# The end of a mixture-of-experts kernel: adding two partial sums by transfers in DRAM instead of in SBUF

**Profiler page.** How to read it: one execution, slowest core, us unless ns; L and a number is a source line. 1 busy time by engine, 2 the same in 40 slices (tenths; PEclk the granted TensorE clock), 3 DMA queues, 4 the chain that set the end, 5 groups by cost and what they waited for, 6 DMA issues and landing times.

```text
span 430.1 us, 7963 instructions
## 1 busy us (share of the span) xinstructions
PE 366.0 (85%) x1837; PEld 301.1 (70%) x1837; DVE 356.8 (83%) x743; ACT 283.4 (66%) x452; POOL 203.7 (47%) x357
## 2 busy tenths in 40 slices
PE   3899899999999999672599999999999999998000
PEld 3687787888888887451478888888888888886000
DVE  3999888999999978767489999999999999996042
ACT  3627247566656655445289999999999999995000
POOL 6322235566666655543725445545445567433100
PEclk9899999999999999785599999999999999999655
DMA  7993977267332111111379999999999999983599
GB/s 271 315 254 95 327 221 237 62 227 234 99 101 75 50 52 47 54 40 39 71 277 300 377 369 363 351 357 388 367 365 392 378 311 380 379 262 53 120 422 350
DMA packets 30554, 101.44 MB, mean 236 GB/s; under 512 B 6731, under 2 KB 7371, under 8 KB 25776
## 3 DMA queue, kind: packets, MB, share of 16 engines
q1 hardware_dynamic: 23552, 90.68, 57.4%
q0 software_dynamic: 6240, 10.10, 11.6%
q10 hardware_dynamic: 720, 0.21, 0.2%
HBM read 88.40 MB, written 18.28 MB: 248 GB/s over the span
## 4 chain that ended last, share of the span: by engine, by line
PE 44%; DMA 5%; DVE 2%; issue 1%; ACT 1%; SPq 1%; POOLq 0%; ACTq 0%; DVEq 0%
PE bank L1703 25%; PE bank L1727 12%; PE bank L1687 4%; DMA ring<-odd_sums 3%; PE bank L1712 2%; DMA sums<-xt,row_idx 1%; DMA small<-token_rows,slot_row 1%; SPq L501 1%; PE bank L1550 0%; DVE ring L1477 0%; ACT m_all L895 0%; DVE hot_lo L1155 0%; DVE attn L1056 0%; ACT id_lo L812 0%; DVE x L1392 0%
## 5 line engine op out<-in xcount | busy, mean ns | idle before, releaser
L1416 DVE TENSOR_TENSOR w_lo<-ring,w_hi 128x1024 fp32r<-128x1024 f32 x38 | 46.3, 1217 | 2.7 <-DMA small<-token_rows,slot_row 2.7
L1421 DVE TENSOR_TENSOR w_lo<-ring,w_hi 128x1024 fp32r<-128x1024 f32 x37 | 45.1, 1218 | 0.0
L1416 DVE TENSOR_TENSOR m_all<-ring,m_all 128x1024 fp32r<-128x1024 f32 x36 | 43.8, 1216 | 0.0
L1703 PE MATMUL bank<-m_all,late 128*128 128x512 f32 x144 | 41.4, 408 | 0.4 <-ACT m_all L895 0.2
L895 ACT CAST w_hi<-ring 128x1024 fp32r<-128x1024 f32 x38 | 40.1, 1056 | 0.0
L901 ACT CAST w_hi<-ring 128x1024 fp32r<-128x1024 f32 x37 | 39.4, 1064 | 0.0
L895 ACT CAST m_all<-ring 128x1024 fp32r<-128x1024 f32 x36 | 38.0, 1057 | 0.2 <-issue 0.2
L640 POOL DMA_INDIRECT small<-token_rows,slot_row x24 | 26.7, 1111 | 10.7 <-issue 10.7
L1703 PEld LDWEIGHTS bank<-m_all,late 128*128 128x128 f32 x144 | 25.8, 190 | 6.1 <-ACT m_all L895 1.2
L1539 PE MATMUL bank<-m_all,late 128*128 128x512 f32 x96 | 27.1, 427 | 0.7 <-ACT late L738 0.7
L1727 PE MATMUL bank<-w_hi,late 128*128 128x512 f32 x74 | 26.2, 434 | 1.1 <-ACT late L913 1.1
(11 more groups left out here) (267 smaller groups left out, 1055.7 us busy)
## 6 DMA issues: line engine op xcount, KB each, us to landing
ring<-in_L_ffn_w_gate_up_dram SPq DMA_DIRECT2D x37, 1024.0 KB, 7.7
ring<-in_L_ffn_w_down_dram SPq DMA_DIRECT2D x37, 512.0 KB, 9.0
xt<-in_x_dram SPq DMA_DIRECT2D x53, 64.0 KB
sums<-h SPq DMA_DIRECT2D x12, 256.0 KB, 2.1
odd_sums<-h SPq DMA_DIRECT2D x12, 256.0 KB, 3.3
token_rows<-xf SPq DMA_DIRECT2D x11, 272.0 KB, 2.1
ring<-sums SPq DMA_DIRECT2D x4, 736.0 KB, 8.1
ring<-odd_sums SPq DMA_DIRECT2D x4, 736.0 KB, 9.4
```

What stands on the lines that cost most here:

```text
L1416: dve.tensor_tensor(wgu_lo[u][:, half, :], wgu[w][:, half, :], wgu_hi[u][:, half, :], ALU.subtract).then_inc(wgu_lo_ready, 1)
L1421: dve.tensor_tensor(wdn_lo[u], wdn[w], wdn_hi[u], ALU.subtract).then_inc(wdn_lo_ready, 1)
L1703: last = pe.matmul(p_gu[u][:, :], (xeT_lo if part == 1 else xeT)[u][:, k, :], (wgu_lo if part == 2 else wgu_hi)[u][:, k, :], start=(part = ...
```

**Old kernel.**

| | before |
|---|---|
| median of 3 runs | 430.88 us (430.74 to 431.45) |
| the profiled execution's own time | 431.84 us, span 430.1 us |
| PE busy | 366.0 us (85%) |
| DVE busy | 356.8 us (83%) |
| POOL busy | 203.7 us (47%) |
| ring<-sums, ring<-odd_sums | 4 + 4 transfers of 736 KB |
| last expert result on ACT | ends at 398.9 us |
| last DVE add | 422.69 to 424.38 us |

**Reference program.**

```python
h = _L0_tok_ref(x, W, b, g1, b1, g2, b2)                    # patches, norm, matmul, norm
h = h + _L0_attn_ref(_layernorm(h), ...)
h = h + _L0_ffn_ref(_layernorm(h), w_cls, bias, w_gate_up, w_down)
# _L0_ffn_ref: top 8 of 64 by softmax score, 32 of them real experts
gu = einsum('ech,ehf->ecf', buf, w_gate_up); g, u = split(gu, 2)
y = einsum('eci,eih->ech', silu(g) * u, w_down)             # E 32, I 256, H 512
out = einsum('tk,tkh->th', w_r, y_of_each_token) * (1 + w_z.sum(-1))
```

**Change tried.** POOL no longer signals SP when all blocks have been added. It issues four plain transfers itself, from `odd_sums` to `sums`, both in DRAM, which add to their destination. SP waits for each of them and copies that part of `sums` to the output, from DRAM to DRAM. The loads to SBUF and the four DVE additions are gone. POOL reads the two block counts ahead of both waits instead of one by one. Each part is still 128 pieces of 5,888 bytes, 23,552 bytes apart.

```diff
@@ SP
-            sp.wait_ge(all_added[0], 1)
-            sp.wait_ge(all_added[1], 1)
             for c in range(PARTS):
-                for u in range(2):
-                    sp.dma_start(part[u][c], flat_sums[u][:, c * PART:(c + 1) * PART]).then_inc(part_loaded[c], 16)
-            for c in range(PARTS):
-                sp.wait_ge(part_added, c + 1)
-                sp.dma_start(out_d[:, c * PART:(c + 1) * PART], part[0][c]).then_inc(out_stored, 16)
+                sp.wait_ge(part_added[c], 16)
+                sp.dma_start(out_d[:, c * PART:(c + 1) * PART], flat_sums[0][:, c * PART:(c + 1) * PART]).then_inc(out_stored, 16)
             sp.wait_ge(out_stored, 16 * PARTS)
@@ POOL
+            blocks = [pool.value_load(over_list[0:1, E + RING + 2 + u:E + RING + 3 + u], min_val=0, max_val=E // 2) for u in range(2)]
             for u in range(2):
-                odd_even = pool.value_load(over_list[0:1, E + RING + 2 + u:E + RING + 3 + u], min_val=0, max_val=E // 2)
-                pool.wait_ge(scattered[u], (odd_even + E // 2) * 16)
+                pool.wait_ge(scattered[u], (blocks[u] + E // 2) * 16)
                 stand(pool)
-                pool.sem_inc(all_added[u], 1)
+            for c in range(PARTS):
+                pool.dma_start(flat_sums[0][:, c * PART:(c + 1) * PART], flat_sums[1][:, c * PART:(c + 1) * PART],
+                               accum_op=ALU.add).then_inc(part_added[c], 16)
@@ DVE
-            for c in range(PARTS):
-                dve.wait_ge(part_loaded[c], 32)
-                dve.tensor_tensor(part[0][c], part[0][c], part[1][c], ALU.add).then_inc(part_added, 1)
```

More of the change, by code:

```diff
@@ L251, in audio_tower @@
         flat_sums = [z[0:T, :].rearrange("t d -> (t d)").rearrange("(p n) -> p n", p=P) for z in (acc_d, odd_d)]
-        part = [[flat[:, (u * PARTS + c) * PART:(u * PARTS + c + 1) * PART] for c in range(PARTS)] for u in range(2)]
         YRING = 4
@@ L270, in audio_tower @@
         out_stored, odd_zeroed = sem("out_stored"), sem("odd_zeroed")
-        part_loaded, part_added = [sem(f"part_loaded{c}") for c in range(PARTS)], sem("part_added")
+        part_added = [sem(f"part_added{c}") for c in range(PARTS)]
         stood = sem("stood")
@@ L306, in audio_tower @@
         silu_done, act_ready, act_transposed, actT_copied = sem("silu_done"), sem("act_ready"), sem("act_transposed"), sem("actT_copied")
-        down_done, y_ready, scattered, all_added = sem("down_done"), sem("y_ready"), [sem(f"scattered{u}") for u in range(2)], [sem(f"all_added{u}") for u in range(2)]
+        down_done, y_ready, scattered = sem("down_done"), sem("y_ready"), [sem(f"scattered{u}") for u in range(2)]
         def stand(eng):
```

**Predicted.** The DMA engines alone were taken to bind the end: 1.5 us start, 18.4 adds (13.5 at best), 7.4 copies and 2.5 end, 29.8 us (24.9 to 29.8) against 25.9. Forecast 434.5 us, 8 in 10 between 427 and 444.

**Outcome.** The kernel needs nearly the same time, 0.35% more.

| | before | after |
|---|---|---|
| median | 430.74 us (430.22 to 431.45, 6 runs) | 432.54 us (432.27 to 433.42, 6 runs) |
| ratio to before | | 1.0035 (95% interval 1.002 to 1.0051) |
| profiled execution, its span | 431.84 us, 430.1 us | 433.42 us, 431.7 us |
| last indirect add starts on POOL | 399.80 us | 399.10 us |
| from there to the end of the span | 30.3 us | 32.6 us |

The change made the kernel slower by 0.35%: 1.5 us by the ratio, 1.8 us by the medians. The forecast was 434.5 us (427 to 444): the side was right, but 3.8 us were forecast where 1.8 were measured. Each profiled execution was about 1 us slower than its kernel's median (1.1 us before, 0.9 us after; the one after was the slowest of its six).

The account below looks back on a forecast made before the run.

Parts of the forecast that it names:

- the side: Whole kernel: slower than before by over 0.2%, chance 0.70; within 0.2%, 0.08; faster by over 0.2%, 0.22.
- The end is bound by the DMA engines: After the last expert result, 25.9 us: DMA engines alone bind; DVE's adds hide behind them, but for the last, 1.69 us.
- The price of the adds: POOL's adding transfers, 2.94 MB: 18.4 us at 160 GB/s for sixteen engines, 13.5 us at 218 GB/s.
- The fast side, 426 us: Adding packets mostly fixed cost, about 0.3 us each: adds take 9.6 us, end near 426 us; faster had chance 0.22.
- The copies at the loads' rate, 7.4 us: Output copies from DRAM, 2.94 MB: 7.4 us at the loads' rate, maybe slower as they read DRAM too.
- The start, 1.5 us: After the last indirect add lands: 1.5 us until POOL's first transfer moves data.
- The end, 2.5 us: Close of the kernel: 2.5 us for the last landing, SP's wait and the last completion.

**Why the prediction was wrong in size and right in its side.**

The main cause of the measured outcome: an adding transfer takes the DMA engines as long as the two loads that it replaces, so that taking out 5.9 MB of loads gained nothing. An adding packet of 5,888 bytes took an engine 0.460 us and a plain one 0.225; the adds were 15.3 us of work for sixteen engines and the loads had been 15.6. With plain copies in place of the adds (the output then lacks the sum) the kernel took 428.2 us, 0.7% less than the kernel before, where the changed one took 0.35% more.

The 1.5 to 1.8 us lost are smaller terms, told apart only in one profiled execution of each kernel: first data 0.4 us later, 0.5 us more work, and 1.2 us more in which engines stand empty. The last is nearly all at the end of the data, where one packet took 1.92 us and a second engine was late. That execution was 0.9 us slower than the median of its kernel, so part of it may be chance.

**The end is bound by the DMA engines: right.** They were 102 to 104% busy in the middle of it before and after, and the vector engine's additions, which the change removed, had been hidden but for the last one.

**The price of the adds: wrong, and this is the step that failed.** The prediction put them at 18.4 us, from 160 GB/s over a 4.5 us stretch with the last of the indirect adds of 2 KB rows. That stretch holds slow packets, up to 0.56 us (203 ns in the mean, 178 in the median), and 2 KB rows go a little slower for each byte (11.5 GB/s for an engine by the median, against 12.8 for 5,888 bytes). Measured were 15.3 us, and 213 GB/s when the adds ran alone. The better estimate stood in the same rows, the busy slices at about 218 GB/s, which the prediction carried only as its lower bound of 13.5 us; the point forecast sat at the top of its own sum of 24.9 to 29.8 us.

In the prediction's terms the changed kernel's end took 2.4 us to the first data, 15.3 of adds, 8.0 of copies and 2.3 for the rest, 28.0 us in all, where 1.5, 18.4, 7.4 and 2.5 had been forecast, 29.8. The adds are 3.1 us too dear; the start and the copies, 0.9 and 0.6 us too cheap, hid half of it. With 15.3 in place of 18.4 alone the sum comes to 26.7 us against 25.9 before, and the forecast to 431.5 us. The side would have held by 0.8 us only, so its clear margin was in part luck.

**The fast side, 426 us by an adding packet with mostly a fixed cost: wrong.** With packets of half the size the kernel took the same time (ratio to the kernel before 1.0034 beside 1.0035), and such a packet took 242 ns in place of 460. It is paid by the byte. With plain copies in place of the adds, in the same queue, a packet took 234 ns (median), so it is the adding that is paid. The page "DMA: Bandwidth & Descriptors" of the Trainium skill, in its section "SDMA does more than copy", calls an add on the DMA engines an elementwise reduce of two streams; it gives no rate for it. Two streams, twice the time would fit the 0.460 us; that the destination's bytes are what costs the second half was not tested by itself.

**The copies at the loads' rate, 7.4 us: nearly.** They took 8.0, where the stores had taken 7.2. Beside adds a copy's packet took 238 ns; with only copies running it took anything from 225 ns (418 to 424 GB/s for 2 to 4 us) to 330, in means of 2 us. In the kernel with plain copies in place of the adds both kinds of transfer took 285 to 292 ns in the mean, which is why it gained only 4.5 of the 7.5 us that the packets' prices promised. What makes some of them slow stays open: the kernel before copied out from DRAM in place of SBUF (its output then lacks a part of the sum) took the same time (ratio 1.0006, 0.9993 to 1.002).

**The start, 1.5 us: too short.** From the landing to the first data it was 2.4 us, 0.4 more than by the SP queue.

**The end, 2.5 us: right in size, 2.3, but not for its reasons.** The prediction thought only of landings and hand-overs, and missed the order of the queue. Before, all loads stood ahead of all stores in one queue, so the last part landed early and stores of other parts filled the wait for its addition. Moved to two queues, engines take from both in turn (207 packets of one and 206 of the other in 8 us), and the last part lands late. This costs time with no adding transfer at all. With the stores issued by ACT, and nothing else changed, the kernel before took 1.0 us more (ratio 1.0023, 1.001 to 1.0036); with the loads issued by POOL it took 2.3 us more, 0.7 of them a later start. Both had 1.4 us in which no data moved, ahead of the last store.

In the changed kernel the last add's data ended 21.05 us after the last indirect add's, where it came at 18.0 with the copies behind the adds in one queue. But there the copies of other parts filled most of the wait: the dip ahead of the last copy is worth 0.2 us. How much of its 1.5 to 1.8 us the two queues cost isn't shown. With one queue the last data came 1.3 us earlier, and 1.7 with three of the four copies in it; most of that difference lies in the two late engines of the changed kernel's one profile. Five other profiles with adds or plain copies in POOL's queue, two of them with both queues mixed, had 0.5 to 0.9 us of empty engines in the last 2.5 us, where this one had 1.8.

The page "DMA: Bandwidth & Descriptors" of the Trainium skill, in its section "Issuing engines are not separate DMA queues", says that DMAs from several engines interleave on the same 16 DMA engines and that issuing from several saves only sequencer time. The interleaving agrees with the 207 to 206; the kernel with ACT's stores adds that it can cost, where the transfers depend on each other.

**What stays open.** Neither is it shown that one queue would win any time back: with POOL issuing all the copies, and with POOL issuing three of them, the kernel took 0.78% and 0.63% more than before, since POOL's closing drain set the end, 3.2 and 2.5 us after the SP queue was done. What made one packet of the last copy take 1.92 us, and whether that recurs, one profile doesn't tell. And the differences of the ends are larger than those of the whole times: from the start of the last indirect add the changed kernel took 2.3 us more, and in the medians 1.5 to 1.8. In its profile that add started 0.7 us earlier; in those of the other kernels it started anywhere from 398.2 to 400.9 us. One profile for a kernel doesn't tell whether this is chance.

**What to carry to other kernels.**

Price an adding transfer at twice a plain one for each byte (0.460 us beside 0.225 for 5,888 bytes here), from packets in full flow and not from a stretch with its start in it: it replaces two loads and an addition at no gain where the DMA engines are what is full. Where the last step of a pipeline waits for a transfer, keep what it waits for ahead of everything else in one queue; with stores in a second queue the engines took turns, and no data moved for 1.4 us ahead of the last store. Before explaining a late end by a mechanism, look for single slow packets, and compare the profiled execution with the median. Look also at what each engine does after its last instruction: a DMA issued from POOL late in the kernel can keep POOL's closing drain running past the end of all data.

**What the runs showed of the hardware that I had not expected.**

- POOL's closing drain outlasts its transfers. In all seven kernels in which POOL issued the closing section's adds, loads or copies it ended 3.6 to 3.9 us after the last data of POOL's queue. Where POOL's own last copy was the end of the kernel that was 3.2 us after the SP queue had seen the copy land and had drained. In the changed kernel it ended at 428.2 us, 3.8 us after the last add's data, and cost nothing there.
- Copies from DRAM to DRAM are uneven. Among themselves they ran at 418 GB/s for 4 us (227 ns for a packet of 5,888 bytes), but at 306 GB/s for 10 us in the kernel with plain copies in place of the adds. The kernel before copied out from DRAM at no cost (ratio 1.0006).
- The DMA engines gave two queues the same number of packets, 207 and 206 in 8 us, although an adding packet takes twice the time.
- A single packet can hold up the end: one of 5,888 bytes took 1.92 us, and its engine ended 0.6 us after all others.
